# A two-way clipped scan: the clip of the backward chain moves from VectorE to GpSimd in 14 of 19 blocks

### What does this kernel compute?

```python
def _ssm_scan(x_ssm, A, Bm, C, reverse):
    def step(h, x_t):
        h = jnp.clip(h * A[None] + x_t[:, :, None] * Bm[None], -10.0, 10.0)
        y = jnp.einsum('bid,id->bi', h, C)
        return (h, y)
    h0 = jnp.zeros((Bb, di, ds), x_ssm.dtype)
    _, ys = jax.lax.scan(step, h0, jnp.swapaxes(x_ssm, 0, 1), reverse=reverse)
    return jnp.swapaxes(ys, 0, 1)
...
out_f = _ssm_scan(x_ssm, A, B_mat, C_mat, reverse=False)
out_b = _ssm_scan(x_ssm, A, B_mat, C_mat, reverse=True)
out = (out_f + out_b) * 0.5 * jax.nn.silu(gate)
```

### Which lines change?

A new constant names blocks 3 to 16. In these, GpSimd clips the backward state, waiting for the backward multiply-add of the same position through `b_step` and raising `b_step` for the next; VectorE leaves that clip out. Blocks 0 to 2, 17 and 18 are as before. In GpSimd's program the clips stand between the scatter and the gather of the expert rows.

```diff
@@ -118,6 +118,7 @@
 SLOTS = MT + 8
 KEY = 32768.0
+POOL_CLIPS = range(FIRST_KEPT, WINDOWS - 2)
@@ -566,6 +567,11 @@
             for t in range(TILES):
                 pool.indirect_dma_start(d_x0, bass.IndirectOffsetOnAxis(ap=slots[:, t, 0:1], axis=0), xs[:, t, :], None).then_inc(x0_sent, 16)
+            for w in POOL_CLIPS:
+                for j in range(WIN):
+                    cur = scan[way(w, 1)][w % 2][:, WIN - 1 - j, :, :]
+                    pool.wait_ge(b_step, 2 * WIN * w + 2 * j + 1)
+                    pool.tensor_scalar(cur, cur, -H_MAX, H_MAX, ALU.max, ALU.min).then_inc(b_step, 1)
             for k in range(2):
                 pool.wait_ge(y0_out[k], 16 * (TILES0 // 2))
@@ -1263,6 +1269,8 @@
                         dve.scalar_tensor_tensor(cur, prev, decay[:, 0:1], cur, ALU.mult, ALU.add).then_inc(step, 1)
                     for step, cur in ((f_step, cur_f), (b_step, cur_b)):
+                        if step is b_step and w in POOL_CLIPS:
+                            continue
                         dve.wait_ge(step, 2 * WIN * w + 2 * j + 1)
                         dve.tensor_scalar(cur, cur, -H_MAX, H_MAX, ALU.max, ALU.min).then_inc(step, 1)
```

### What does the profiler show before the change?

One profiled execution on the slowest core, in us unless ns is written; L12 is line 12 of the kernel. 1 busy time (PEld: TensorE's weight loads), 2 busy tenths in 40 slices (PEclk: granted clock), 3 DMA queues, 4 the chain that ended last, 5 costly groups with the idle time before them and its releaser, 6 DMA issues.

```text
span 1235.1 us, 18873 instructions
## 1 busy us (share of the span) xinstructions
PE 968.8 (78%) x5804; PEld 589.2 (48%) x5806; DVE 951.4 (77%) x1993; ACT 706.1 (57%) x1316; POOL 329.1 (27%) x313
## 2 busy tenths in 40 slices
PE   0843599999998968577777899898989897676784
PEld 0522388888887844332222555555656552111112
DVE  7399999999999568666888898566656566878744
ACT  0597688888886024103666666566556565444472
POOL 0249200000005010777763000000000004775563
PEclk9966699999998969686999999999999998878888
DMA  8700021212111103892342566765676664331212
GB/s 293 268 24 9 16 63 53 67 54 69 52 42 37 27 0 116 186 195 65 66 68 42 139 163 164 167 173 148 183 165 170 172 150 78 61 65 44 44 44 58
DMA packets 125740, 123.48 MB, mean 100 GB/s; under 512 B 17427, under 2 KB 106475, under 8 KB 125611
## 3 DMA queue, kind: packets, MB, share of 16 engines
q1 hardware_dynamic: 114597, 100.05, 31.8%
q0 software_dynamic: 9216, 18.89, 5.7%
q10 hardware_dynamic: 1830, 3.34, 1.2%
HBM read 79.49 MB, written 43.13 MB: 99 GB/s over the span
## 4 chain that ended last, share of the span: by engine, by line
PE 46%; DVE 31%; ACT 7%; DMA 6%; issue 4%; SPq 4%; ACTq 2%; DVEq 0%
DVE arena L1264 10%; PE psum L1028 8%; DVE nmh L1436 7%; PE psum L859 7%; PE psum L1095 5%; ACT arena L655 5%; DMA arena<-in_w 5%; PE psum L984 5%; DVE arena L1267 4%; PE psum L1009 3%; PE psum L1106 3%; DVE resid L1501 3%; PE psum L925 2%; ACTq L371 1%; PE psum L1084 1%
## 5 line engine op out<-in xcount | busy, mean ns | idle before, releaser
L1436 DVE TENSOR_REDUCE nmh<-psum 128x1 f32<-128x512 f32 x512 | 328.2, 685 | 122.3 <-PE psum L984 104.0
L655 ACT ACTIVATE arena<-arena,ABC 128x256 f32<-128x256 f32 x608 | 254.4, 497 | 46.6 <-PE psum L859 23.9
L859 PE MATMUL psum<-arena 128*128 128x256 f32 x1024 | 231.3, 386 | 14.7 <-DVE arena L1267 8.1
L600 POOL DMA_INDIRECT arena<-d_ys,slots x128 | 122.2, 955 | 432.9 <-DMA d_ys<-xsT 369.8
L859 PEld LDWEIGHTS psum<-arena 128*128 128x128 f32 x1024 | 195.7, 193 | 43.7 <-DVE arena L1267 12.1
L1264 DVE SCALAR_TENSOR_TENSOR arena<-arena,decay 128x512 f32<-128x512 f32 x302 | 212.5, 745 | 2.4 <-ACT arena L655 1.9
L984 PE MATMUL psum<-arena 51*128 51x512 bf16 x512 | 107.9, 415 | 85.7 <-DVE nmh L1436 72.7
L589 POOL DMA_INDIRECT d_xs<-xsT,slots x128 | 124.7, 975 | 83.6 <-issue 83.6
L1267 DVE TENSOR_SCALAR arena<-arena 128x512 f32<-128x512 f32 x304 | 115.2, 421 | 0.0
L1009 PE MATMUL psum<-arena 51*128 51x512 bf16 x512 | 106.2, 415 | 5.1 <-ACT up L730 2.7
L730 ACT ACTIVATE silu_g<-psum,small 128x1024 f32<-128x1024 f32 x64 | 71.3, 1114 | 65.1 <-PE psum L1009 49.5
(11 more groups left out here) (245 smaller groups left out, 1424.5 us busy)
## 6 DMA issues: line engine op xcount, KB each, us to landing
arena<-in_w SPq DMA_DIRECT2D x192, 152.0 KB, 2.3
d_xs<-zeros SPq DMA_DIRECT2D x50, 256.0 KB, 2.1
act<-d_xs SPq DMA_DIRECT2D x96, 128.0 KB, 2.7
d_ys<-xsT SPq DMA_DIRECT2D x96, 128.0 KB, 2.3
corner_p<-d_runs SPq DMA_DIRECT2D x32, 192.0 KB, 6.9
w_gu<-in_w_gu SPq DMA_DIRECT2D x13, 256.0 KB, 2.6
up<-in_w_gu SPq DMA_DIRECT2D x12, 256.0 KB, 2.7
d_parts<-arena SPq DMA_DIRECT2D x6, 512.0 KB, 2.7
```

Of the source, the lines that this page charges most:

```text
L600: pool.indirect_dma_start(ybuf[t % YBUFS][k], None, d_ys, bass.IndirectOffsetOnAxis(ap=slots[:, t, k:k + 1], axis=0)).then_inc(y_in[t % YB ...
L655: last = sc.activation(of_state(w, c), both_ways(w, h), ACT.Copy, scale=ABC[:, 1, c:c + 1])
L859: last = pe.matmul(bank[5 + v % 2][:, 2 * h * P:2 * (h + 1) * P], diagC[:, c, :], of_state(w, c), start=(c == 0), stop=(c == CH - 1))
L1436: dve.tensor_reduce(nmh[:, n % 2, b * QT + q, a:a + 1], bank[(2, 3, 5)[u % 3]].rearrange("p (a n) -> p a n", a=1), X, ALU.max, negate=True ...
```

### What were the times without the change?

| | |
|---|---|
| measured | 1244.04 us, median of 3 (1235.79 to 1246.89) |
| the profiled execution | 1236.98 us; its span 1235.1 us |
| busy over the span | TensorE 968.8 us (78%), VectorE 951.4 (77%), ScalarE 706.1 (57%), GpSimd 329.1 (27%) |
| VectorE multiply-add, line 1264 | 302 records, 212.5 us, 745 ns each |
| VectorE clip, line 1267 | 304 records, 115.2 us, 421 ns each |
| 183.8 to 427.0 us (243.2 us) | TensorE 232.25 us busy, VectorE 231.78, ScalarE 176.85, GpSimd 18.09; granted clock 0.98 |
| 253.5 to 288.3 us (34.8 us, two blocks) | TensorE 33.91 us busy, VectorE 34.71, ScalarE 29.58, GpSimd 0.00; granted clock 1.00 |
| GpSimd gathers, line 573 | 16, 17.5 us, 1095 ns each |
| GpSimd memset of 128x1, line 548 | 98 ns |

### Faster or slower?

Slower: a run takes 6.7% more time than it did.

The changed kernel took 1327.26 us, the median of 4 runs (1323.66 to 1329.71), beside 1245.47 us for the kernel before (1235.79 to 1248.13). The ratio, estimated from the single runs, is 1.0669, with a 95% interval of 1.0606 to 1.0733: 82 us slower. The direction was forecast, the size was not: 1284 us was predicted, and 1327 lies just above the range.

The account below looks back on a forecast made before the run. VectorE was taken to set the scan's pace, TensorE right behind. Clips excluding VectorE's work would add 0.45 us in each of 112 positions, 50 us, less some 10 hidden: about 40 us, predicted 1284 us, range 1237 to 1325.

Parts of the forecast that it names:

- What bounds the scan: In the scan VectorE sets the pace: 2.00 us a position, eight making 16.0 of the 17.48 us between contraction starts.
- the cap of 8 us: Most the change could gain: TensorE waits for clips only 8.1 us, though up to 37 us leaves VectorE.
- The GpSimd clip: Backward clip of 512 columns on GpSimd, estimated from a copy and a memset: 98 + 226 x 512 / 168 = 0.79 us.
- the 1.0 us that VectorE has of its own: Between backward multiply-adds VectorE has 0.33 + 0.66 = 1.0 us of other work; the clip fits if both engines run freely.
- How the position adds up: If the clip excludes VectorE's operations on the same memory, a position costs 1.33 + 0.33 + 0.79 = 2.45 us, 0.45 more.
- Contention as the cause: GpSimd's clip and VectorE's operations on the same memory exclude each other in the scan, costing 50 us over 112 positions.
- The evidence for contention: GpSimd's 16 scatters beside the early scan took 3121 ns each, against 1095 ns for later gathers; no row showed exclusion directly.
- The additions from PSUM hide: VectorE's additions from PSUM, 1.3 us a block, can hide some 10 us of the 50 us loss, leaving about 40.

### Why the size was missed and the direction was right

**The main cause.** A clip of 512 columns takes 2.03 us on GpSimd where VectorE does it in 0.42, and each position's backward multiply-add waits for the clip of the position before. A position became one lap of that chain, 0.75 + 0.08 + 2.02 + 0.04 = 2.89 us, in place of the 2.00 us of VectorE's work. Over 14 blocks, each 23.16 us long where it was 17.39, this is 81 us of the measured 82. Giving 256 of the clip's 512 columns back to VectorE, with the handovers left as they are, shortened the GpSimd clip to 1.18 us and the time from 1327.3 to 1247.8 us, although VectorE then had more to do.

**What bounds the scan: right.** VectorE set the pace before with 2.00 us a position, and its relief could bring little, as TensorE waited for the clips only 8.1 us in the whole scan. No run removed VectorE's work without adding contention, so the cap of 8 us was argued, not shown.

**The GpSimd clip: the step that failed.** It was estimated at 0.79 us, from a GpSimd copy of 168 columns that took 324 ns. A copy is not a clip. Clipping a scratch tile while VectorE stood still took 1.92 us for 512 columns and 1.06 for 256: 3.4 ns for each further column, against 1.3 in the copy's estimate. The prediction held that such a clip would fit into the 1.0 us that VectorE has of its own if both engines ran freely; at 1.92 us it does not fit even then. With the right term, even without any contention, the backward chain would have been 0.75 + 0.1 + 1.92 + 0.04 = 2.8 us, and the loss 8 x 2.8 - 17.4 = 5.0 us a block, 70 us in all. The Trainium skill ("GPSIMD Engine Reference", "Engine selection") calls GpSimd roughly line-rate for operations with one input; the 1.92 us measured here for a clip with one input and two operations, against 0.42 on VectorE, does not bear that out.

**How the position adds up: wrong in form.** The prediction put VectorE's work and the clip in series, 1.33 + 0.33 + 0.79 = 2.45 us. The trace shows a chain of the backward half alone, with the forward multiply-add and most of the forward clip inside the GpSimd clip's 2.03 us. Two errors worked against each other: the clip was too short by 1.2 us, and 0.8 us of VectorE's work was counted though it is hidden. That the direction came out right was in part luck: with its own clip of 0.79 us the prediction drew the whole loss from contention, which can account for at most 12 of the 82 us.

**Contention as the cause: real, but not what cost the time.** In the changed kernel the forward multiply-add grew from 0.75 to 0.98 us, yet VectorE then waits 0.80 us for GpSimd anyway, so nothing comes of it. What may lie on the chain is 2.03 - 1.92 = 0.10 us a position, 12 us in all. Where VectorE has no slack, contention costs in full: GpSimd clips that nothing waits for, run beside the unchanged scan, made it 49 us slower. The Trainium skill ("SBUF — State Buffer", "Who interferes with whom") states that a VectorE instruction with two inputs in SBUF contends with a GpSimd one that reads SBUF, and calls the ports that they share an exclusive lock. The trace agrees that such a multiply-add is held up, but not for the whole clip: beside a clip of 2.03 us that began at 297.67, a multiply-add from 298.50 on ran its normal 0.75 us. In the changed kernel the forward multiply-adds that start 0.29 to 0.50 us behind the GpSimd clip all end 1.27 us behind its start, as if kept out for about the first half microsecond only.

**The evidence for contention: right in kind, misread in size.** The prediction took it as a sign of contention that GpSimd's 16 scatters beside the early scan had a mean of 3121 ns, against 1095 for the later gathers. Their spread says more (minimum, median and maximum in ns, then first and last start):

```profile
L568 POOL DMA_INDIRECT d_x<-xsT,slots x16: 963/1091/8880, 76.6 to 122.3; - x16
...
L573 POOL DMA_INDIRECT xnT<-d_y,slots x16: 954/1032/1766, 377.5 to 397.8; - x16
```

The medians are 1091 and 1032 ns, although nearly all of both groups ran beside the scan. Eleven scatters took 1.0 to 1.3 us, so the engines can run side by side. The last five, of 3.9 to 8.9 us, make the mean. The timeline of the kernel before shows what they waited for:

```profile
95.93 8.27 POOL L568 DMA_INDIRECT d_x<-xsT,slots  x1 [0.30 <-issue]
103.28 1.27 DVE L1276 TENSOR_TENSOR act<-silu_g,psum 128x512 f32<-128x512 f32 x2
104.51 8.87 POOL L568 DMA_INDIRECT d_x<-xsT,slots  x1 [0.30 <-issue]
112.46 0.67 DVE L1283 TENSOR_TENSOR resid<-resid,psum 128x512 f32<-128x512 f32 x1
113.68 8.27 POOL L568 DMA_INDIRECT d_x<-xsT,slots  x1 [0.30 <-issue]
```

Through each of these scatters VectorE runs multiply-adds and clips on SBUF without a pause, and each of the five ends 0.91 or 0.92 us after VectorE begins an operation that takes one input from PSUM. GpSimd clips of a scratch tile met the same fate beside the early scan: two ended 1.85 and 1.86 us after VectorE began such an operation, and one of 16.5 us ended 1.78 us after VectorE had stopped. So a GpSimd operation can be kept out through many VectorE operations in a row. What lets others in between stays open. In the changed kernel it did not happen: VectorE pauses in every position, and all 112 clips took 2021 to 2029 ns.

**The additions from PSUM hide: right, and more than was counted.** The prediction let them give back 10 us. A position that holds them is no longer than the others, which gives back about 19 us: 112 x 0.89 = 100 us of longer positions became 81.

### What carries over to other kernels?

Before an operation moves to another engine inside a recurrence, count the lap: duration there plus both handovers plus what stays, against the pace that the whole loop has now. Take the duration from that engine running that very kind of operation; here a GpSimd copy and memset made a two-operation `tensor_scalar` look 2.4 times too cheap. And GpSimd used beside a full VectorE is not free even where nothing waits for it: look at what VectorE's operations lose while both touch SBUF. Before a mean duration is taken as evidence, look at its minimum, median and maximum: here 5 of 16 operations carried the whole difference, and their ends named what had held them.

### What did the runs show of the hardware?

- GpSimd took 1.92 us for a clip of 128 x 512 float32 with VectorE idle, and 1.49 us with one operation in place of two, beside a VectorE reduction; in the changed kernel's scan it took 2.03 us, with a spread of 2021 to 2029 ns over 112 clips.
- GpSimd operations that began while VectorE ran multiply-adds and clips on SBUF without a pause took up to 8.9 us (scatters, otherwise about 1.1 us) and 16.5 us (a clip, otherwise 1.92 us). They ended just behind VectorE's next operation with an input in PSUM, or its next pause. Other GpSimd operations beside the same kinds of VectorE operations were not held up like that.
- A GpSimd copy of 512 columns that began at 10.01 us, as VectorE began a subtraction of 2.29 us with two inputs in SBUF at 10.00, took 2756 ns and ended 0.48 us behind the subtraction. So what such a copy takes alone was not measured. The other way round, a VectorE clip of 512 columns that began just behind a GpSimd clip took 0.83 us, 0.4 more than otherwise.
- TensorE's granted clock was 1.00 over two blocks of the kernel before, and 0.87 to 0.93 over the blocks of the changed kernel, where TensorE pauses 3.65 us in most. There the lower level of 1.2 GHz, which it had for part of each block, cost nothing, as the contraction had time to spare. With 384 columns on GpSimd and blocks of 20 us, TensorE paused 2.36 us ahead of most contractions. The mean was 1.00 in two blocks and 0.85 in four later ones, where it kept TensorE busy 19.9 of 20.0 us and made a later block start about 0.9 us late.
